# Routed expert units of a two-layer mixer kernel: groups of 2, 4, 5, 4, 1 token tiles in place of 4, 4, 4, 4, and each group's units spread evenly over its slots

## The chip, the cores and the metric

The kernel runs on one core of one Trainium2 chip. Its time is device microseconds of one execution. TensorE (PE) multiplies matrices and overlaps loading its weights (PEld); VectorE (DVE), ScalarE (ACT) and GpSimd (POOL) do elementwise work; SyncE (SP) issues most transfers and computes nothing. Each engine takes its instructions in program order, and they meet through semaphores.

## What is computed

Activations of 8 x 1024 tokens with 128 channels pass two layers, each between two layer norms and with a residual. The first is a recurrent mixer with 16 heads; the second is a mixture of 8 experts, of which each token takes two, beside one expert that all tokens share. Cut to what matters:

```python
x = x + _layernorm(rwkv_mixer(_layernorm(x)))
xf = _layernorm(x)                                        # 8192 tokens x 128
shared = new_gelu(xf @ Wfc_s + bfc_s) @ Wproj_s + bproj_s # hidden 512
topk_p, topk_i = top_k(softmax(xf @ Wr), 2)               # 8 experts, 2 per token
for e in range(8):
    h = new_gelu(xf @ Wfc[e] + bfc[e]) @ Wproj[e] + bproj[e]
    routed = routed + h * gate[:, e:e + 1]
x = x + _layernorm(shared + routed)
```

## The kernel before

The tokens are cut into 16 **tiles** of 512. The program is one long list of some 375 **slots** (`for z in SLOTS`, on every engine). Tile t enters at slot 16t, and stage s of it stands at slot 16t + s, so a new tile enters every 16 slots and about four tiles are under way at once. The constants `Z_...` are the stages: 15 to 24 the recurrent part (eight steps p of `a_kv` on POOL, `a_toep` on PE, `a_prod` on DVE), 26 to 28 the group norm on DVE (`g_chain`, `g_yn`), 44 the router's logits, 45 to 47 routing and ranks on DVE, 54 to 57 `scatter`. A slot has no fixed length: it lasts until the engines have passed it.

The expert work is cut into **units** of 512 rows. A unit that starts at m takes slots 4m to 4m+3 for its first product (`fc`, PE, then `gelu`, ACT), 4m+4 to 4m+7 for the second (`proj`, PE), slot 4m+8 for `evict` (ACT) and 4m+9 for `y_store` (SP). There is one **shared** unit ("S", u) per tile, at m = 4u + 11, and there are **routed** units ("X", g, i). So a stretch from one shared unit to the next is 16 slots, has room for three routed units besides, and I call it a **period**.

Routed units work on **groups** of tiles. For each tile POOL scatters the token rows into a DRAM buffer sorted by expert (`scatter`, eight indirect transfers). After the group's last tile DVE builds a table of blocks (`blocks(g)`, at that tile's slot 47), and units of four blocks of 128 rows can start. The number of units of a group is fixed for the worst case of padding: 10 for four tiles. SP loads a unit's rows transposed (`x_load`, four transposing transfers, into one of three buffers), and stores its result (`y_store`, four transfers). When the group's last unit is stored, POOL **gathers** each tile's rows back (`gather`, eight indirect transfers), SP fetches the shared part (`c_acc`), DVE adds them (`combine`), ACT squares (`f_sq`), POOL takes the inverse root (`f_rs`), DVE writes the result (`f_out`), SP stores it (`f_store`).

`schedule()` places the units; the tables `FC_AT`, `PROJ_AT`, `EVICT_AT`, `LOAD_AT`, `STORE_AT`, and `GATH_AT`, `COMB_AT`, `FSQ_AT`, `FRS_AT`, `OUT_AT` for the rest, follow from it:

```python
for k, n in enumerate(X_NO):                       # k counts routed units
    z = 16 * LAST[g] + Z_SCAT + 5
    put(LOAD_AT, max(z, 4 * UNIT_M[X_NO[k - 2]] + 1) if k >= 2 else z, k)
...
    ready = 4 * UNIT_M[X_NO[XU0[g] + XUNITS[g] - 1]] + 10
    if 16 * step + 9 < ZTAIL:
        gathers = [16 * step + 9 + i for i in range(4)]
    else:
        tail = max(ready, gathers[-1] + 1, done[-2] + 1)
        gathers = [tail + i for i in range(4)]
        spots = (tail, tail + 6, tail + 7, tail + 8, tail + 9)
```

Before, the units stand so (m of the routed ones; the shared are at 11, 15, ... 71): group 0 at 28-30, 32-34, 36-38, 40; group 1 at 44-46, 48-50, 52-54, 56; group 2 at 60-62, 64-66, 68-70, 72; group 3 at 76 to 85. Nothing stands at 12 to 26 except shared units, nor at 41, 42, 57, 58, 73, 74, 75. I call the stretch behind the last shared unit (m = 71, slot 284) the **tail**.

In SP's order, slot for slot: `a_xT`, `x_load`, `y_store`, `b_xT`, `c_acc`, `f_store`. `x_load(k)` waits until the unit three before it has passed its first product; `y_store` waits for the eviction; `evict(n)` waits until the unit two before it has been stored.

Of the kernel before, what the change touches and what calls it, by code (L numbers as in the profile page):

```python
# [39 lines left out]

GROUP = (4, 4, 4, 4)
GROUPS = len(GROUP)
FIRST = [sum(GROUP[:g]) for g in range(GROUPS)]
GROUP_OF = [g for g in range(GROUPS) for _ in range(GROUP[g])]
BLK = 4
CAP = [n * TOK for n in GROUP]
XUNITS = [-(-((2 * cap + E * (P - 1)) // P) // BLK) for cap in CAP]
# [3 lines left out]
BLKMAX = max(NBLK)  # L53
LAST = [FIRST[g] + GROUP[g] - 1 for g in range(GROUPS)]

# [7 lines left out]
Z_SCAT = 54  # L63
# [6 lines left out]

def schedule():
    at = {4 * u + Z_LG // 4: ("S", u) for u in range(TILES)}
    free = 0
    for g in range(GROUPS):
        m = max(free, 4 * LAST[g] + (Z_SCAT + 10) // 4)
        for i in range(XUNITS[g]):
            while m in at:
                m += 1
            at[m] = ("X", g, i)
            m += 1  # L80
        free = m
    return at


UNIT_AT = schedule()
UNITS = [UNIT_AT[m] for m in sorted(UNIT_AT)]
UNIT_M = sorted(UNIT_AT)
# [9 lines left out]
for k, n in enumerate(X_NO):  # L97
    g = UNITS[n][1]
# [6 lines left out]
for u in range(TILES):  # L105
    g = GROUP_OF[u]
    for i in range(4):
        put(SCAT_AT, 16 * u + Z_SCAT + (i if u + 1 < TILES else i // 2), (u, i))
    ready = 4 * UNIT_M[X_NO[XU0[g] + XUNITS[g] - 1]] + 10
    step = max(step + 1, -(-(ready - 9) // 16))  # L110
    if 16 * step + 9 < ZTAIL:
        gathers = [16 * step + 9 + i for i in range(4)]
        spots = (16 * step + 6, 16 * step + 25, 16 * step + 26, 16 * step + 27, 16 * step + 30)
# [4 lines that stand above are left out]
# [22 lines left out]
def build(nc, x, maa_k, maa_v, maa_r, maa_g, decay, faaaa, wr, wk, wv, wg, wo, ln_w, ln_b,  # L140
          wfc_s, bfc_s, wproj_s, bproj_s, w_router, wfc, bfc, wproj, bproj, out):
    ctx = ExitStack()
    with ctx:
# [94 lines left out]
        def one_row(name, n, dt=F32):  # L238
# [31 lines left out]

        s = {n: sem(n) for n in (
            "params_in rest_in br_in w_in0 w_in1 w_row0 w_row1 x_in0 x_in1 x_in2 x_in3 x_in4 x_in5 x_in6 x_in7 x_in8 "
            "out_done0 out_done1 zsrc zfill0 zfill1 zfill2 zfill3 const pool_set setup_t setup_ev set_d set_a set_p toep_e toep_m toep_d "
            "wmix wa_ev late_t late_ev late_lo r_sub br_zero br_n br_hi "
            "w_sub w_hi w_sc w_sum w_mean w_pr w_lo "
            "a_st a_mv a_ve a_rs a_nmr a_xn a_xh a_xl a_xT0 a_xT1 a_edge a_p a_ev a_g a_kr a_rT_ps a_KV_ps a_rT a_kvm a_stt "
# [1197 lines left out]
```

How the kernel before makes its waits and increments, by code:

```python
        def past(eng, name, value):  # L298
            if value > 0:
                eng.wait_ge(s[name], value)
# [31 lines left out]
        @block.sync  # L332
# [11 lines left out]
            sp.dma_start(woraw, wo).then_inc(s["params_in"], 16)  # L344
            sp.dma_start(xd[:, 0, Q:2 * Q, :], xv[:, 0, Q:2 * Q, :]).then_inc(s["x_in1"], 16)
            sp.dma_start(wrt[:, :], w_router).then_inc(s["rest_in"], 16)
            sp.dma_start(wrtb[:, :], w_router[C - 1:C, :].rearrange("a c -> (a c)").partition_broadcast(P))\
              .then_inc(s["rest_in"], 16)
            sp.wait_ge(s["br_zero"], 1)
            for r in (0, 32):
                sp.dma_start(bprow[r:r + 1, 0:C], bproj_s.rearrange("(a c) -> a c", a=1)).then_inc(s["br_in"], 16)
# [3 lines left out]
            def w_load(i):  # L355
                e = E if i == 0 else i - 1
                if i >= 2:
                    sp.wait_ge(s["w_lo"], i - 1)
                    sp.wait_ge(s["w_pr"], J * (i - 1))
                sp.dma_start(w_fc[i % 2], wfc[e] if e < E else wfc_s).then_inc(s[f"w_in{i % 2}"], 16)
                src = wfc[e] if e < E else wfc_s
                sp.dma_start(w_last[i % 2][:, :], src[C - 1:C, :].rearrange("a c -> (a c)").partition_broadcast(P))\
                  .then_inc(s[f"w_in{i % 2}"], 16)
                src = wproj[e] if e < E else wproj_s
                sp.dma_start(w_pr[i % 2].rearrange("p (j c) -> p j c", c=C), src.rearrange("(j p) c -> p j c", p=P))\
                  .then_inc(s[f"w_in{i % 2}"], 16)
```

## Time and profile before

| | us |
|---|---|
| median of 3 runs | 980.37 (978.08 to 981.25) |
| the profiled execution, its own time | 977.32 |
| its span, first to last instruction | 975.5 |
| PE busy | 758.9 (78%) |
| DVE busy | 588.1 (60%) |
| POOL busy | 528.8 (54%) |
| ACT busy | 421.1 (43%) |

Mean granted TensorE clock: 0.906 of full speed. The busy shares are means over three stages that behave differently: the first third, in which few units run; the middle; and the tail. The times of the stages are read from the stretches between shared units.

### The profile page before, as it was taken

How to read it: one execution, taken by the hardware profiler on the slowest of the kernel's cores; microseconds unless marked ns; L12 is line 12 of the kernel's file. 1: busy time of each engine (PE TensorE's matmuls, PEld its weight loads, DVE VectorE, ACT ScalarE, POOL GpSimd, SP SyncE). 2: the span in 40 equal slices, each digit the busy share in tenths (PEclk: the TensorE clock that was granted, in tenths of full speed). 3: DMA queues.
4: the chain of work that ended last, by engine and by line, in shares of the span. 5: the costliest groups of instructions: out<-in, count | busy, mean ns of one | idle time of the engine just before them, and what ended most of it. 6: DMA issues, size and time to landing. Idle time of an engine off the chain costs nothing.

```text
span 975.5 us, 20015 instructions
## 1 busy us (share of the span) xinstructions
PE 758.9 (78%) x5900; PEld 589.5 (60%) x5900; DVE 588.1 (60%) x1757; ACT 421.1 (43%) x1043; POOL 528.8 (54%) x594
## 2 busy tenths in 40 slices
PE   1457567787879999998999999879998995998400
PEld 1234354554648787876778787747776884877300
DVE  3376796997887565669847595977585331121022
ACT  3635655434254545454544545353634542443111
POOL 4356455646456353437384757476756476461273
PEclk9987797896889999999999999998998997999855
DMA  6988969412022222302141414042514334253231
GB/s 190 298 288 284 287 248 339 129 34 55 20 58 71 61 64 58 77 24 68 41 121 33 119 45 108 25 108 48 118 41 113 82 105 125 72 141 105 67 89 45
DMA packets 168058, 107.36 MB, mean 110 GB/s; under 512 B 91779, under 2 KB 142091, under 8 KB 167958
## 3 DMA queue, kind: packets, MB, share of 16 engines
q1 hardware_dynamic: 159766, 89.29, 32.0%
q0 software_dynamic: 8192, 16.79, 6.5%
q8 instruction: 56, 0.92, 0.4%
q14 instruction: 44, 0.36, 0.1%
HBM read 24.22 MB, written 62.91 MB: 89 GB/s over the span
## 4 chain that ended last, share of the span: by engine, by line
PE 39%; DVE 18%; SPq 18%; issue 10%; DMA 5%; POOL 5%; ACT 4%; POOLq 0%; DVEq 0%; ACTq 0%
PE bank L1211 37%; SPq L415 9%; POOL yg L604 3%; DMA xTt<-xhl 3%; DVE prod L895 2%; SPq L429 2%; DVE y L905 2%; SPq L394 2%; SPq L378 2%; DVE gtm L930 2%; DMA yg<-in_L_ffn_bfc 1%; DVE dl L983 1%; DVE gsq L927 1%; SPq L385 1%; DVE xha L864 1%
## 5 line engine op out<-in xcount | busy, mean ns | idle before, releaser
L1211 PE MATMUL bank<-wexp,hid 128*128 (+1 forms) x1792 | 262.2, 290 | 0.0
L1211 PEld LDWEIGHTS bank<-wexp,hid 128*128 128x128 f32 x1792 | 219.3, 193 | 15.4
L725 ACT ACTIVATE hid<-bank 128x512 f32<-128x512 f32 x224 | 131.7, 595 | 177.1 <-PE bank L1211 172.2
L1211 PE MATMUL bank<-kv,toep 128*128 128x256 f32 x512 | 144.0, 408 | 30.3 <-DVE prod L895 12.1
L604 POOL DMA_INDIRECT yg<-rows,slots x128 | 125.2, 978 | 60.0 <-issue 36.2
L1211 PE MATMUL bank<-xX,wexp 128*128 128x128 f16 x1920 | 138.5, 221 | 14.5 <-DMA xX<-rows 11.3
L563 POOL TENSOR_TENSOR kv<-rkv 128x512 f32<-128x512 f32 x128 | 135.8, 1075 | 20.3 <-PE bank L1211 20.1
L587 POOL DMA_INDIRECT rows<-xhl,slots x128 | 126.2, 986 | 37.6 <-issue 36.8
L1211 PEld LDWEIGHTS bank<-xX,wexp 128*128 x1920 | 123.9, 99 | 20.9 <-issue 16.6
L1211 PEld LDWEIGHTS bank<-kv,toep 128*128 128x128 f32 x512 | 94.1, 201 | 49.1 <-issue 27.1
L895 DVE TENSOR_TENSOR prod<-bank,rkv 128x512 f32<-128x512 f32 x128 | 87.2, 681 | 26.9 <-PE bank L1211 26.7
L1086 DVE SCALAR_TENSOR_TENSOR acc<-yg,gk,acc 128x128 f32<-128x128 f32 x128 | 34.9, 344 | 86.3 <-DMA yg<-rows,slots 52.4
L904 DVE TENSOR_REDUCE y<-prod 128x32 f32<-128x256 f32 x128 | 79.1, 618 | 5.4
L1211 PE MATMUL bank<-xTt,wexp 128*128 128x512 f16 x192 | 58.4, 417 | 29.1 <-DMA xTt<-xhl 26.0
L905 DVE TENSOR_REDUCE y<-prod 128x32 f32<-128x256 f32 x128 | 77.7, 607 | 0.0
L1211 PE MATMUL bank<-wa_lo,xta 128*128 128x384 f16 x128 | 47.1, 368 | 34.8 <-DMA xta<-xha 21.0
L1211 PE MATMUL bank<-wa_hi,xta 128*128 128x384 f16 x256 | 71.7, 366 | 0.0
L731 ACT ACTIVATE yw<-bank 128x512 f32<-128x512 f32 x56 | 33.4, 597 | 70.0 <-PE bank L1211 61.3
L523 POOL TENSOR_SCALAR ave<-amv 128x4 f32<-128x4 f32 x16 | 3.1, 191 | 101.9 <-DVE amv L854 101.6
L1211 PE MATMUL bank<-wexp,onesr 64*128 (+1 forms) x224 | 50.9, 227 | 6.3 <-ACT yw L731 4.6
L648 ACT ACTIVATE rkv<-bank 128x384 f32<-128x384 f32 x64 | 30.7, 487 | 55.6 <-PE bank L1211 55.1
L1211 PEld LDWEIGHTS bank<-wexp,onesr 64*128 64x128 f16 x224 | 20.7, 93 | 54.2 <-issue 44.0
(183 smaller groups left out, 1078.5 us busy)
## 6 DMA issues: line engine op xcount, KB each, us to landing
rows<-ob SPq DMA_DIRECT2D x136, 256.0 KB, 3.9
rows<-yw SPq DMA_DIRECT2D x160, 64.0 KB
shared<-yw SPq DMA_DIRECT2D x64, 64.0 KB
acc<-shared SPq DMA_DIRECT2D x16, 256.0 KB
out<-ob SPq DMA_DIRECT2D x16, 256.0 KB, 2.4
xres<-in_L_attn_x SPq DMA_DIRECT2D x7, 512.0 KB, 7.2
xX<-rows SPq DMA_TRANSPOSE x160
yg<-in_L_ffn_Wfc SPq DMA_DIRECT2D x8, 256.0 KB, 2.7
```

Source lines behind the costliest of these rows:

```text
L415: sp.dma_start_transpose(dst[:, b], rows_of[g][bass.ds(v, P), :].bitcast(F16))\
L563: pool.tensor_tensor(kv[n % 3][:, :].rearrange("p (f n m) -> p f n m", n=N, m=N), k.unsqueeze(3).to_broadcast([P, 2 * Q, N, N]), v.unsquee ...
L587: pool.indirect_dma_start(out=rows_of[g].bitcast(F16), out_offset=bass.IndirectOffsetOnAxis(ap=slots[:, 2 * Q * u + i:2 * Q * u + i + 1], ...
L604: pool.indirect_dma_start(out=yg[u % 2][:, P * i:P * (i + 1)], out_offset=None, in_=rows_of[g], in_offset=bass.IndirectOffsetOnAxis(ap=slo ...
L648: return act.activation(o, i, ACT.Copy, scale=scale)
L725: act.activation(hid[:, n % 2, j, :], bkF[j % 2][:, :], ACT.Gelu_apprx_tanh, scale=FC_DESCALE)\
L731: act.activation(yw[n % 2][:, :], bkP[:, :], ACT.Copy, scale=PROJ_DESCALE).then_inc(s["y_ev"], 1)
L895: dve.tensor_tensor(prod[n % 2][:, :].rearrange("p (f n m) -> p f n m", n=N, m=N), bkT[n % 2][:, :].rearrange("p (f n m) -> p f n m", n=N, ...
L904: dve.tensor_reduce(y4[:, 2 * p], p5[:, 0], AX.X, ALU.add)
L905: dve.tensor_reduce(y4[:, 2 * p + 1], p5[:, 1], AX.X, ALU.add).then_inc(s["a_red"], 1)
L1086: dve.scalar_tensor_tensor(out=a, in0=yg[u % 2][:, (Q * k + q) * P:(Q * k + q + 1) * P], scalar=gk[:, 2 * Q * u + Q * k + q:2 * Q * u + Q ...
L1211: return pe.matmul(o, lhsT, rhs, start=start, stop=stop, **k)
```

## The change

`GROUP` becomes (2, 4, 5, 4, 1). The units per group become 6, 10, 12, 10, 4: 42 routed units in place of 40. `schedule()` no longer puts a group's units into the first free places. It counts the free places from where the group is ready to where the next is, and spreads the units evenly over them; where there are fewer places than units it fills them one after another. One semaphore more is named.

```diff
-GROUP = (4, 4, 4, 4)
+GROUP = (2, 4, 5, 4, 1)
...
 def schedule():
     at = {4 * u + Z_LG // 4: ("S", u) for u in range(TILES)}
-    free = 0
+    ready = [4 * LAST[g] + (Z_SCAT + 10) // 4 for g in range(GROUPS)]
+    end = ready[-1] + sum(XUNITS)
+    first = 0
     for g in range(GROUPS):
-        m = max(free, 4 * LAST[g] + (Z_SCAT + 10) // 4)
-        for i in range(XUNITS[g]):
-            while m in at:
-                m += 1
-            at[m] = ("X", g, i)
-            m += 1
-        free = m
+        first = max(first, ready[g])
+        spots = [m for m in range(first, end) if m not in at]
+
+        room = sum(m < ready[g + 1] for m in spots) if g + 1 < GROUPS else 0
+        n = XUNITS[g]
+        for i in range(n):
+            first = spots[i * room // n if room > n else i]
+            at[first] = ("X", g, i)
+        first += 1
     return at
```

The routed units then stand at m = 20, 22, 25, 28, 30, 33 (group 0); 36, 37, 40, 41, 44, 45, 48, 49, 52, 53 (group 1); 56-58, 60-62, 64-66, 68-70 (group 2); 72 to 81 (group 3, tiles 11 to 14); 82 to 85 (group 4, tile 15). `blocks(g)` runs at tiles 1, 5, 10, 14, 15 in place of 3, 7, 11, 15. In the tail, `gather` stands at slots 297 (tile 6), 303 (7), 319 (8), 323 (9), 329 (10), 334 (11), 339 (12), 344 (13), 349 (14), 354 (15); before, at 297 (7), 303 (8), 319 (9), 323 (10), 329 (11), 350 (12), 354 (13), 360 (14), 364 (15). The last `f_store` moves from slot 373 to slot 363.

The first place is ACT, in slots 152 to 156, from the first copy of the mixer's products of one tile (`rkv`) to its gate (`gT`). Before, a third routed unit's activations (`hid`) stand between the copies:

```order
L648 ACTIVATE rkv<-bank5 128x48x8
L725 ACTIVATE hid<-bank0 128x512
L648 ACTIVATE rkv<-bank7 128x48x8
L689 ACTIVATE sq<-y 128x512
L725 ACTIVATE hid<-bank1 128x512
L648 ACTIVATE rkv<-bank5 128x48x8
L725 ACTIVATE hid<-bank0 128x512
L648 ACTIVATE rkv<-bank7 128x48x8
L725 ACTIVATE hid<-bank1 128x512
L731 ACTIVATE yw0<-bank2 128x512
L679 ACT_TABLE_LOAD
L679 ACTIVATE gT1<-bank5 128x512
```

After, at the same place (the lines have moved down by four):

```order
L652 ACTIVATE rkv<-bank5 128x48x8
L652 ACTIVATE rkv<-bank7 128x48x8
L693 ACTIVATE sq<-y 128x512
L652 ACTIVATE rkv<-bank5 128x48x8
L652 ACTIVATE rkv<-bank7 128x48x8
L735 ACTIVATE yw0<-bank2 128x512
L683 ACT_TABLE_LOAD
L683 ACTIVATE gT1<-bank5 128x512
```

The four `hid` rows of the third unit are gone from this period: it has two routed units now.

The second place is SP, from the last tile's transposition `b_xT(15)` (slot 281, `xTt`). Before, the next things are a store of a routed unit of group 2 and an `f_store`, and no load stands there:

```order
L402 DMA_TRANSPOSE xTt<-xhl 128x8x128
L385 TENSOR_LOAD tbl
L386 ISA
L429 ISA
L429 DMA rows<-yw 128x128
L429 ISA
L429 DMA rows<-yw 128x128
L429 ISA
L429 DMA rows<-yw 128x128
L429 ISA
L429 DMA rows<-yw 128x128
L440 DMA out<-ob 128x4x128
```

After, the first two loads of group 3 (the unit at m = 72 and the one at 73; one is shown) come first:

```order
L406 DMA_TRANSPOSE xTt<-xhl 128x8x128
L389 TENSOR_LOAD tbl
L390 ISA
L419 DMA_TRANSPOSE xX<-rows 128x2x128
L419 ISA
L419 DMA_TRANSPOSE xX<-rows 128x2x128
L419 ISA
L419 DMA_TRANSPOSE xX<-rows 128x2x128
L419 ISA
L419 DMA_TRANSPOSE xX<-rows 128x2x128
```

So SP's row of loads for the tail begins 16 slots earlier, at slot 283 in place of 299, and is 14 loads long in place of 10.

The third place is POOL at the program's end: gathers (`yg`) and inverse roots (`fve`, `frs`). Before, the first row here is the whole gathers of tiles 12 and 13, and the other two `yg` rows are those of tiles 14 and 15:

```order
L604 DMA yg<-rows,slots 128x128 x16
L523 TENSOR_SCALAR fve<-fss 128x4
L525 TENSOR_TENSOR frs<-fve,neghalf 128x4
L604 DMA yg<-rows,slots 128x128 x4
L523 TENSOR_SCALAR fve<-fss 128x4
L525 TENSOR_TENSOR frs<-fve,neghalf 128x4
L604 DMA yg<-rows,slots 128x128 x12
L523 TENSOR_SCALAR fve<-fss 128x4
L525 TENSOR_TENSOR frs<-fve,neghalf 128x4
L523 TENSOR_SCALAR fve<-fss 128x4
L525 TENSOR_TENSOR frs<-fve,neghalf 128x4
```

After, each tile's last two transfers stand behind the root of the tile before; the rows are the end of tile 12's and the gathers of 13, 14 and 15:

```order
L608 DMA yg<-rows,slots 128x128 x8
L527 TENSOR_SCALAR fve<-fss 128x4
L529 TENSOR_TENSOR frs<-fve,neghalf 128x4
L608 DMA yg<-rows,slots 128x128 x8
L527 TENSOR_SCALAR fve<-fss 128x4
L529 TENSOR_TENSOR frs<-fve,neghalf 128x4
L608 DMA yg<-rows,slots 128x128 x8
L527 TENSOR_SCALAR fve<-fss 128x4
L529 TENSOR_TENSOR frs<-fve,neghalf 128x4
L608 DMA yg<-rows,slots 128x128 x2
L527 TENSOR_SCALAR fve<-fss 128x4
L529 TENSOR_TENSOR frs<-fve,neghalf 128x4
```

In POOL's order the root of tile u now stands before the last part of the gather of tile u + 1, and five tiles (11 to 15) wait for the stores of groups 3 and 4 where four (12 to 15) waited for group 3.

## Rows read from the trace of the kernel before

**Rows 1.** The profile page: span.

```profile
span 975.5 us, 20015 instructions
```

**Rows 2.** Stretches between first activations of shared units: length, then columns named.

```profile
core 0: us, PE busy (x) PEld busy (x) DVE busy (x) ACT busy (x) POOL busy (x), PEclk, DMA share, GB/s
121.20:281.00 159.80, 118.55 (x628) 79.94 (x628) 136.79 (x369) 69.55 (x169) 92.19 (x102) 0.84 0.41 133
202.60:236.90 34.30, 27.98 (x153) 18.44 (x153) 29.00 (x82) 15.55 (x36) 19.88 (x23) 0.85 0.16 40
...
281.00:422.90 141.90, 138.79 (x1201) 112.65 (x1202) 90.68 (x298) 71.27 (x149) 65.76 (x73) 0.99 0.26 63
422.90:465.40 42.50, 37.66 (x272) 28.02 (x270) 35.23 (x88) 18.95 (x40) 22.40 (x25) 0.96 0.19 49
465.40:609.10 143.70, 138.99 (x1201) 112.82 (x1202) 99.47 (x319) 73.52 (x165) 86.18 (x95) 0.99 0.32 78
609.10:653.30 44.20, 38.29 (x277) 28.48 (x274) 39.66 (x118) 20.12 (x49) 27.13 (x30) 0.96 0.25 65
653.30:753.00 99.70, 86.28 (x743) 70.61 (x744) 66.72 (x185) 42.46 (x103) 66.95 (x71) 0.95 0.35 82
753.00:788.30 35.30, 35.19 (x337) 29.74 (x334) 9.97 (x52) 17.17 (x44) 16.13 (x19) 0.93 0.32 86
```

**Rows 3.** Timeline of ACT: first activations of units at m = 71 and 72.

```profile
788.27 0.60 ACT L725 ACTIVATE hid<-bank 128x512 f32<-128x512 f32 x1
...
796.27 0.60 ACT L725 ACTIVATE hid<-bank 128x512 f32<-128x512 f32 x1
```

**Rows 4.** Timeline of all engines at 458 us: start, length, engine, line.

```profile
458.34 5.77 DVE L930 TENSOR_TENSOR gtm<-gsq,gve 128x64 f32<-128x64 f32 x1
458.91 1.05 POOL L549 TENSOR_TENSOR kend<-rkv,wend 128x512 f32<-128x512 f32 x1
...
460.92 2.08 POOL L563 TENSOR_TENSOR kv<-rkv 128x512 f32<-128x512 f32 x2
```

**Rows 5.** Timeline of POOL in a full period with a gather.

```profile
536.32 1.09 POOL L587 DMA_INDIRECT rows<-xhl,slots  x1 [0.17 <-issue]
...
546.61 0.99 POOL L604 DMA_INDIRECT yg<-rows,slots  x1 [0.30 <-issue]
...
560.09 1.06 POOL L549 TENSOR_TENSOR kend<-rkv,wend 128x512 f32<-128x512 f32 x1
```

**Rows 6.** Timeline of PE behind the first block table.

```profile
250.06 2.05 PE L1211 MATMUL bank<-kv,toep 128*128 128x256 f32 x4 [3.30 <-DVE tbl L1073]
```

**Rows 7.** Timeline of SP's queue in the tail; xX loads, yw stores.

```profile
783.25 1.24 SPq L402 DMA_TRANSPOSE xTt<-xhl  x1
788.38 1.89 SPq L429 DMA_DIRECT2D rows<-yw  x4
...
858.89 5.41 SPq L415 DMA_TRANSPOSE xX<-rows  x4
...
868.19 5.12 SPq L415 DMA_TRANSPOSE xX<-rows  x4
...
877.29 5.12 SPq L415 DMA_TRANSPOSE xX<-rows  x4
...
888.02 5.12 SPq L415 DMA_TRANSPOSE xX<-rows  x4
893.79 5.78 SPq L429 DMA_DIRECT2D rows<-yw  x8
```

**Rows 8.** Timeline of POOL: first gather of tile 12, of tile 15.

```profile
917.33 1.05 POOL L604 DMA_INDIRECT yg<-rows,slots  x1 [22.65 <-DMA rows<-yw]
...
950.68 0.94 POOL L604 DMA_INDIRECT yg<-rows,slots  x1 [0.30 <-issue]
```

**Rows 9.** Timeline of ACT in the tail: an eviction, a square.

```profile
887.48 0.60 ACT L731 ACTIVATE yw<-bank 128x512 f32<-128x512 f32 x1 [2.77 <-DMA rows<-yw]
891.93 0.31 ACT L741 ACTIVATE ob<-acc 128x128 f32<-128x128 f32 x1 [3.85 <-DVE acc L1086]
```

More of the change, by code:

```diff
@@ L272, in build @@
             "params_in rest_in br_in w_in0 w_in1 w_row0 w_row1 x_in0 x_in1 x_in2 x_in3 x_in4 x_in5 x_in6 x_in7 x_in8 "
-            "out_done0 out_done1 zsrc zfill0 zfill1 zfill2 zfill3 const pool_set setup_t setup_ev set_d set_a set_p toep_e toep_m toep_d "
+            "out_done0 out_done1 zsrc zfill0 zfill1 zfill2 zfill3 zfill4 const pool_set setup_t setup_ev set_d set_a set_p toep_e toep_m toep_d "
             "wmix wa_ev late_t late_ev late_lo r_sub br_zero br_n br_hi "
```

## The prediction

> **What bounds the kernel now.** I read the page for the span [rows 1], then looked up in ACT's timeline where each unit's first `gelu` stands, and took these times as the edges of stretches [rows 2]. That gives the length of each period. Three regimes are to be seen.
>
> Periods without routed units: four take 159.8 us, 39.95 each, the shortest 34.3 [rows 2]. PE is busy 118.55 of 159.8 us, DVE 136.79: neither is full. Here the tile's chain from engine to engine sets the pace. Full periods, with three routed units: 141.9 us for three and 143.7 for three, 47.3 and 47.9 each, with PE busy 138.79 and 138.99 us [rows 2]. Here PE is the bound. Periods with one routed unit take 42.5 and 44.2 us, with PE busy 37.66 and 38.29 [rows 2]. So the first unit costs 3.4 us more than none (43.35 less 39.95), and two more cost another 4.25 us. Units that stand in a period are cheap.
>
> In the tail PE looks full, but SP is behind. The chain of waits passes there through SP's transposing loads again and again. The queue's rows show it issuing without a hole: from 868.19 to 877.29, 9.10 us, from 877.29 to 888.02, 10.73 us, from 858.89 to 868.19, 9.30 us, each for one unit's load, one store and one or two small transfers [rows 7]. PE's own pace is 8.0 us per unit (788.27 to 796.27) [rows 3]. That SP falls behind is also seen in ACT: an eviction waits 2.77 us for a store of the unit two before it, and a square 3.85 us for the combination [rows 9], of which the shared part was issued late.
>
> At the end POOL is the bound: gathers of tile 12 start at 917.33, behind a wait of 22.65 us for stores, those of tile 15 at 950.68, and the span ends at 975.5 [rows 1, 8]. So a tile's gather costs 11.1 us (33.35 / 3), and from the first of four to the end it is 58.2 us.
>
> **The body, up to the last shared unit (788.27).** From S0 to S15 the time is 788.3 - 121.2 = 667.1 us. After the change the fifteen periods hold 0, 0, 2, 1, 2, 1, 2, 2, 2, 2, 2, 3, 3, 3, 3 routed units: 28, where there were 30.
>
> - Zero units, two periods: unchanged but for the first block table, which moves here. When DVE built a table, PE waited 3.30 us for it [rows 6]. The first two periods take 159.8 / 2 = 79.9 at the mean, and 81.4 as the stretches before 202.6 have it (202.6 - 121.2). With 4 us for the table: 85.4.
> - One unit, two periods: 43 each, 86. The 43.35 measured, less a table that both of those held and one of these holds.
> - Two units, seven periods. No such period is in the trace. Its bounds are the periods with one (42.5) and with three (47.9) [rows 2]. PE's work gives 37.98 + (46.3 - 37.98) / 2 = 42.1 us, under the chain's own time, so PE alone does not hold it. Two of the seven have a gather too. There POOL goes from its scatter at 536.32 to `kend` at 560.09, 23.8 us, of which the gather is 13.5 (546.61 to 560.09) [rows 5]; I take 47.5 for these two, as in full periods, since POOL holds them, and 44 for the other five, nearer to the one-unit row. 315 together, 45 at the mean.
> - Three units, four periods: 44.2 becomes 48 with two more units; 99.7 for the next two becomes 96, since their first now follows a full period and not an emptier one; the last is 35.3 as before [rows 2]. 179.3.
>
> Sum 85.4 + 86 + 315 + 179.3 = 665.7, against 667.1: **-1.4 us**. With all seven at 43: -15. With all at 47.5: +16. The units move out of full periods, which get shorter, into early ones, which get longer; there are two fewer in the body, and the tail has the rest.
>
> One thing speaks for the low end. At 458.34 DVE's `gtm` lasts 5.77 us, beside POOL's row of `kend`, `rpow` and `kv` from 458.91 [rows 4]. DVE is held there until POOL's row ends. Most periods without a third unit hold such a wait once, so I keep it in; without it a two-unit period is some 42 us.
>
> The Trainium skill, SBUF — State Buffer, section "SBUF: two separate sides", says that VectorE and GpSimd lock a shared pair of ports, for the whole instruction of the one that has it. By that a wait would end with one POOL instruction, at most 1.1 us here, where this row lasts across five. By the rule the two-unit periods would come out near 42, as in the second rival below; I go by the row.
>
> **The tail.** SP's queue must now load 14 units and store 13 (at m = 69, 70, 71 and 72 to 81) before the last store of group 3, on which the gather of tile 11 waits, with ten small transfers among them. It starts behind `b_xT(15)`, at 784.5 [rows 7]. A load takes 5.12 to 5.41 us and, with the registers, 5.77 to the next thing (888.02 to 893.79) [rows 7]. A pair of load and store, less 0.45 us for each small transfer beside it, is 8.65, 8.85 and 9.85: mean 9.1. So 13 x 9.1 + 5.8 + 10 x 0.45 = 128.6 us: the last store is issued at 913.1, and with 1.5 us to land the gather of tile 11 starts at 914.6. PE would be there sooner: it doesn't set the pace. Before, the first of four gathers started at 917.33; now the first of five starts 2.7 us sooner, and the fifth costs 11.1 us: **+8.4 us**. The roots now stand ahead of each next tile's last two transfers; before, they stood among the gathers too, so I keep 11.1 us per tile.
>
> Group 4 holds tile 15 alone, but that helps nothing here: POOL has five tiles to gather behind SP's late store, and tile 15's own units are done before its turn comes. Bounds: at the fastest stores seen, 1.89 us for four [rows 7], a pair is 8.3 us and the tail -2. At 9.85 per pair it is +18. The load of the first unit comes ahead of two stores that evictions wait for; there is room of some 7 slots for them. The table for tile 15 makes DVE wait for a store of group 2, at slot 287: nothing of DVE's stands behind it until slot 297, so I cost it at nothing; if that store were later than slot 297, `combine(5)` and a `gelu` behind it would wait.
>
> **The sum.** 975.5 - 1.4 + 8.4 = 982.5 us span. The execution's own time is 1.8 above its span: 984.3. The median of the runs lies 3.05 above this execution (980.37 and 977.32): **987 us**, +0.7%.
>
> **The rivals.**
>
> *PE sets the tail's pace.* If SP keeps up, units follow at 8.0 to 8.3 us; the one at m = 81 starts at 796.3 + 9 x 8.3 = 871, its store lands some 20 us later, at 891, and the tail is 891 - 917 + 11 = -15. For it: PE is nearly full there. Against it: SP's rows have no hole. With the body: 980.4 - 1.4 - 15 = 964 us, faster. It decides where a pair takes less than 8.3 us. Chance 0.13.
>
> *Two-unit periods are as short as one-unit ones,* 42.5 us, the DVE waits falling away: seven times 2.5 us less, body -19, tail +8.4, in all 970 us. For it: PE's 42.1 us, and a higher granted clock (0.84 without routed units, 0.99 in full periods [rows 2]). From 43.6 us per period down the whole comes out faster. Chance 0.15.
>
> *Two-unit periods cost as much as full ones,* POOL or the chain holding them: body +16, tail +8.4, in all 1005 us. For it: the full periods' 47.3 includes hardly any DVE wait, and gathers alone take 13.5 us of POOL. Chance 0.12.
>
> *The change does nothing:* body and tail both even, 980 us. Chance 0.1.
>
> The forecast itself has 0.5; its own range is 979 to 996.
>
> **Numbers.** A measurement of this kernel tells 0.3% (3 us) from no change. Faster: 0.13 + 0.15 = 0.28. Same: 0.1, and 0.08 from the forecast's low end, 0.18. Slower: the forecast's other 0.42, and 0.12, 0.54. The range takes in the second rival and reaches up to the first and the third: 966 to 1004, with 0.2 left out.
>
> **What would show it.** The stretch from the first `gelu` of unit m = 71 to the end grows from 187.2 us to some 196. SP's queue has no hole from 784 on. The gather of tile 11 starts some 126 us behind that `gelu`, and five gathers follow 11 us apart. Two-unit periods take 44 to 47 us, with PE busy 42. Wrong it would be if SP waited in the tail, if the gather of tile 11 came within 110 us, or if the two-unit periods came out at 42 or less.

## The result, and the profile after

| | us, median (lowest to highest) | ratio to before, 95% interval |
|---|---|---|
| before, beside it | 979.82 (978.08 to 981.25) | |
| after | 956.19 (953.83 to 962.61) | 0.977 (0.974 to 0.980) |

The change makes the kernel 2.3% faster. The prediction said 987 us, 0.7% slower, within 966 to 1004: the sign was wrong, and the time lies 10 us below the range. The profiled execution took 956.41 us.

The page of the changed kernel, its span and granted clock:

```profile
span 954.7 us, 20550 instructions
...
PEclk9987797889999999999999999999999999989655
```

Its stretches between first activations of shared units (S0 is tile 0's), in the columns of [rows 2]:

```profile
core 0: us, PE busy (x) PEld busy (x) DVE busy (x) ACT busy (x) POOL busy (x), PEclk, DMA share, GB/s
125.70:162.40 36.70, 26.77 (x152) 17.87 (x152) 29.85 (x77) 22.83 (x66) 23.71 (x27) 0.86 0.81 287
162.40:209.20 46.80, 30.97 (x164) 20.89 (x164) 42.12 (x119) 15.50 (x36) 25.93 (x29) 0.82 0.54 184
209.20:285.10 75.90, 71.78 (x567) 56.11 (x567) 60.28 (x191) 39.20 (x85) 43.49 (x48) 1.00 0.26 62
285.10:363.60 78.50, 73.40 (x569) 57.54 (x569) 64.06 (x198) 39.18 (x85) 44.38 (x49) 0.98 0.17 46
363.60:405.30 41.70, 39.48 (x324) 31.12 (x324) 29.86 (x93) 21.31 (x46) 26.96 (x30) 1.00 0.45 95
405.30:447.60 42.30, 39.74 (x327) 31.33 (x327) 34.55 (x105) 22.34 (x52) 28.26 (x33) 1.00 0.30 71
447.60:493.20 45.60, 42.11 (x325) 32.48 (x325) 37.51 (x104) 22.44 (x54) 28.20 (x32) 0.93 0.27 62
493.20:534.00 40.80, 39.56 (x327) 31.37 (x327) 31.01 (x99) 21.23 (x45) 22.16 (x25) 1.00 0.25 66
534.00:579.20 45.20, 41.11 (x326) 32.39 (x326) 33.19 (x106) 21.28 (x45) 22.14 (x25) 0.96 0.16 42
579.20:719.70 140.50, 132.00 (x1154) 108.00 (x1155) 95.95 (x276) 66.48 (x153) 86.64 (x94) 0.99 0.32 80
719.70:756.60 36.90, 34.73 (x334) 29.46 (x332) 12.87 (x64) 17.05 (x43) 16.72 (x20) 0.95 0.30 82
756.60:954.70 198.10, 134.19 (x1274) 115.25 (x1270) 42.98 (x173) 57.76 (x165) 103.28 (x114) 0.83 0.40 101
```

The first two rows are the empty periods, the next two rows hold two periods each with 2, 1, 2, 1 units, then come five periods of two units, three and one of three units, and the tail. The span went from 975.5 to 954.7: S0 stands 4.5 us later, S0 to S15 takes 630.9 us and not 667.1 (-36.2), and the tail 198.1 and not 187.2 (+10.9). No run ties the 4.5 us at the start to the change: in the others S0 stands between 121.8 and 125.2, with the new groups and with the old.

Cut where the routed units compare, the 36.2 us come from here (before by S0, S2, S6, S11, S15 at 121.2, 202.6, 376.1, 609.1, 788.3 us):

| stretch | before: routed units, us | after: routed units, us | difference |
|---|---|---|---|
| S0 to S2 | 0, 81.4 | 0, 83.5 | +2.1 |
| S2 to S6 | 6, 173.5 | 6, 154.4 | -19.1 |
| S6 to S11 | 13, 233.0 | 10, 215.6 | -17.4 |
| S11 to S15 | 10, 179.2 | 12, 177.4 | -1.8 |

S2 to S6 carries the same six units either way; before they stood in two full periods behind two empty ones, now they are spread 2, 1, 2, 1, and 19 us are gone. TensorE's granted clock is 1.00 there (0.98 in the second row), where the empty periods of before had 0.83 to 0.85.

S11 to S15 gains 1.8 us with two units more. Before, the period from S12 took 52.9 us, and PE stood still in it for `kend`, which POOL made late:

```profile
PE bank L1211 <- POOL kend L549: 6.0, 1, 6.0
```

(us in total, times, longest.) After, that period takes 47.4 us and has no such wait. The experiments come back to it.

(The prediction counted 30 units in the body before; there are 29, since the one at m = 72 stands behind S15. No term rests on it.)

SP's queue at the end of group 3's stores, and POOL beside it, answer to [rows 7] and [rows 8]. SP (start, length):

```profile
752.90 11.18 SPq L419 DMA_TRANSPOSE xX<-rows  x8
...
862.66 5.57 SPq L419 DMA_TRANSPOSE xX<-rows  x4
868.89 1.88 SPq L433 DMA_DIRECT2D rows<-yw  x4
...
872.32 5.69 SPq L419 DMA_TRANSPOSE xX<-rows  x4
878.67 1.90 SPq L433 DMA_DIRECT2D rows<-yw  x4
```

POOL, the first gathers of tiles 11 and 12:

```profile
882.02 0.95 POOL L608 DMA_INDIRECT yg<-rows,slots  x1 [15.59 <-DMA rows<-yw]
...
893.53 0.96 POOL L608 DMA_INDIRECT yg<-rows,slots  x1 [0.30 <-issue]
```

SP again issues almost without a hole: from 752 to 881 us it waits 1.7 us in all. Its last store of group 3 has been issued at 880.6, and at 882.02 POOL's gather of tile 11 is let go.

### The profile page after: what moved, and what is told of

Its sections match the earlier page's. It is cut to its first block, busy times and chain, and to the rows that moved or that the text cites. A ratio compares the mean times of both kernels' runs of the same rounds, so it can differ in the third digit from the quotient of the medians.

```text
span 954.7 us, 20550 instructions
## 1 busy us (share of the span) xinstructions
PE 764.3 (80%) x6068; PEld 599.1 (63%) x6068; DVE 585.0 (61%) x1769; ACT 426.4 (45%) x1053; POOL 530.4 (56%) x594
## 4 chain that ended last, share of the span: by engine, by line
PE 47%; SPq 14%; DVE 13%; issue 9%; POOL 6%; DMA 6%; ACT 4%; POOLq 0%; ACTq 0%; DVEq 0%
PE bank L1215 46%; SPq L419 7%; POOL yg L608 4%; DMA xTt<-xhl 3%; SPq L433 2%; DMA yg<-in_L_ffn_bfc 2%; DVE prod L899 2%; DVE y L909 2%; SPq L398 1%; SPq L382 1%; DVE xha L868 1%; SPq L389 1%; DVE y L908 1%; DVE gtm L934 1%; DVE asg L998 1%
## 5 line engine op out<-in xcount | busy, mean ns | idle before, releaser
L1215 PE MATMUL bank<-wexp,hid 128*128 (+1 forms) x1856 | 276.1, 293 | 0.0
L1215 PEld LDWEIGHTS bank<-wexp,hid 128*128 128x128 f32 x1856 | 231.2, 196 | 16.2 <-issue 0.2
L729 ACT ACTIVATE hid<-bank 128x512 f32<-128x512 f32 x232 | 136.1, 595 | 181.5 <-PE bank L1215 175.9
L1215 PE MATMUL bank<-xX,wexp 128*128 128x128 f16 x2016 | 146.9, 221 | 15.6 <-ACT hid L729 12.8
L608 POOL DMA_INDIRECT yg<-rows,slots x128 | 125.3, 979 | 58.7 <-issue 37.2
L1215 PEld LDWEIGHTS bank<-xX,wexp 128*128 x2016 | 130.2, 98 | 26.2 <-issue 19.2
L1215 PE MATMUL bank<-xTt,wexp 128*128 128x512 f16 x192 | 56.2, 404 | 30.7 <-DMA xTt<-xhl 19.7
L1090 DVE SCALAR_TENSOR_TENSOR acc<-yg,gk,acc 128x128 f32<-128x128 f32 x128 | 35.0, 346 | 72.0 <-DMA acc<-shared 47.9
L1215 PE MATMUL bank<-wa_lo,xta 128*128 128x384 f16 x128 | 45.3, 354 | 31.7 <-DMA xta<-xha 20.7
L1215 PE MATMUL bank<-wa_hi,xta 128*128 128x384 f16 x256 | 68.4, 352 | 0.0
L1215 PE MATMUL bank<-wexp,onesr 64*128 (+1 forms) x232 | 53.1, 229 | 11.1 <-ACT yw L735 5.7
L1098 DVE SCALAR_TENSOR_TENSOR ob<-acc,frs,xres 128x128 f32<-128x128 f32 x64 | 18.2, 347 | 59.4 <-POOL frs L529 59.4
```

Of the source, the lines that this page charges most:

```text
L608: pool.indirect_dma_start(out=yg[u % 2][:, P * i:P * (i + 1)], out_offset=None, in_=rows_of[g], in_offset=bass.IndirectOffsetOnAxis(ap=slo ...
L729: act.activation(hid[:, n % 2, j, :], bkF[j % 2][:, :], ACT.Gelu_apprx_tanh, scale=FC_DESCALE)\
L1090: dve.scalar_tensor_tensor(out=a, in0=yg[u % 2][:, (Q * k + q) * P:(Q * k + q + 1) * P], scalar=gk[:, 2 * Q * u + Q * k + q:2 * Q * u + Q ...
L1215: return pe.matmul(o, lhsT, rhs, start=start, stop=stop, **k)
```

## The experiments

Each kernel was timed beside the kernel before, on the same chip. A period's length is from the first activation of one shared unit to that of the next; "units" below are routed units.

**Each part by itself: the spreading.** The new `schedule()` with the old groups.

```diff
-GROUP = (2, 4, 5, 4, 1)
+GROUP = (4, 4, 4, 4)
```

> The new even spreading alone, on the old groups of 4, 4, 4, 4. Three units move from the tail's side into places that were empty, and the full periods of the middle stay mostly full (3, 3, 2, 2 or 3 routed units per period). Theory A (the gain comes from units leaving full periods for nearly empty ones, which needs small first groups): the gain is small, 968 to 980 us, and each period that goes from three units to two shortens by 5 to 7 us. Theory B (the gain comes from the spreading as such, whatever the groups): 958 us or less. The tail from the last shared unit on stays near 187 us by both, or 5 us longer, since three units more stand right behind it and SP has them to load.

Measured: 972.95 us (966.0 to 980.71), ratio 0.990 (0.987 to 0.992), in which its two longest executions, 980.5 and 980.71, are left out. Body 653.2, tail 196.7, 9.5 us longer and not 0 to 5. The whole fits theory A, but not the reason given for it. The units stand 3, 2, 3, 2 to a period there, and the periods from S4 take 47.5, 44.3, 43.6 and 46.2 us. So the two-unit ones (44.3, 46.2) aren't short here, and one of the three-unit ones (43.6) is. A unit in a period's last place (m = 30, say) has its second product only behind the next shared unit, so half of it is worked off in the next period: by work each of these holds some 2.5 units. PE is busy 131.32 of the 135.5 us of the first three:

```profile
283.10:418.60 135.50, 131.32 (x1117) 105.63 (x1118) 90.71 (x296) 68.72 (x145) 67.33 (x73) 0.99 0.27 63
```

**The groups alone:** the new groups with the old `schedule()`, which packs. Units then stand at m = 20-22, 24-26, 36-38 and so on.

```diff
+    free = 0
     for g in range(GROUPS):
+        m = max(free, 4 * LAST[g] + (Z_SCAT + 10) // 4)
+        for i in range(XUNITS[g]):
+            while m in at:
+                m += 1
+            at[m] = ("X", g, i)
+            m += 1
+        free = m
```

> The new groups of 2, 4, 5, 4, 1 alone, each group's units packed into its first free places as before. Theory A (a third unit in a period costs 6 to 10 us, the first two nearly nothing): the body is longer than with spreading, since three early periods are full again while others stand empty: 965 to 975 us. Theory B (only the sum of units moved out of the tail and into the early part counts, not their places): within 3 us of the changed kernel, 956 us. The tail is the changed kernel's by both, 198 us from the last shared unit's first activation to the end.

Measured: 997.64 us (995.39 to 998.68), ratio 1.016 (1.012 to 1.021): slower, and far above both theories (965 to 975, and 956). Body 674.8, tail 196.4. The stretches of S1 to S2, S2 to S4 (six units), S4 to S6 (none), S6 to S7, S10 to S11 and S11 to S12:

```profile
core 0: us, PE busy (x) PEld busy (x) DVE busy (x) ACT busy (x) POOL busy (x), PEclk, DMA share, GB/s
161.60:208.20 46.60, 31.01 (x164) 20.88 (x164) 41.89 (x116) 15.52 (x36) 25.90 (x29) 0.82 0.54 187
208.20:299.60 91.40, 90.34 (x789) 73.02 (x789) 58.90 (x194) 47.09 (x98) 43.07 (x48) 1.00 0.25 61
299.60:380.90 81.30, 61.40 (x349) 43.27 (x348) 62.51 (x197) 32.78 (x79) 49.30 (x54) 0.87 0.18 50
380.90:436.20 55.30, 44.83 (x381) 35.90 (x379) 33.40 (x117) 24.43 (x58) 36.40 (x40) 0.91 0.28 71
573.00:609.80 36.80, 27.47 (x157) 19.02 (x157) 30.42 (x94) 15.58 (x36) 18.63 (x22) 0.91 0.17 46
609.80:663.80 54.00, 46.27 (x383) 36.89 (x382) 33.33 (x111) 24.32 (x57) 37.20 (x41) 0.91 0.34 82
```

The same six units, on the same four periods S2 to S6, take 91.4 + 81.3 = 172.7 us packed and 154.4 spread. In the packed half PE is busy 90.34 of 91.40 us; in the empty half it is idle for 20 us. So neither part alone is the gain: the groups alone lose 1.6%, the spreading alone wins 1.0%, and with the new groups the spreading is worth 4%. A second cost appears, which the prediction had only as two full periods falling from 99.7 to 96 us, without the wait behind it: the full periods from S6 and S11, each behind an empty one in whose last part a gather begins, take 54 to 55 us and not 47. Being behind an empty one is not enough: from S2, with no gather near it, the full period takes 44.4 us. PE's longest wait in the last of these rows:

```profile
PE bank L1211 <- POOL kend L549: 7.0, 1, 7.0
```

In the period from S6 it is 9.2 us. I come back to it below.

**Do one or two units' products cost anything in an empty period?** The kernel before, with PE products that feed nothing at m = 20, 22, 24, 26, of a unit's shape and waiting as a unit's do; no loads, no activations, no stores.

```diff
+FILL = (20, 22, 24, 26)
...
+                if z // 4 in FILL:
+                    filler_fc(z, z % 4)
...
+                if z // 4 - 1 in FILL:
+                    filler_proj(z, z % 4)
```

> The kernel before, with matrix products of no use added on TensorE at the places 20, 22, 24 and 26: as many as two routed units per period have, but no load, no activation, no store. They fill the periods from shared unit 2 to 3 and from 3 to 4, which took 34.3 and 44.1 us at a granted clock of 0.85 and 0.81. Theory A (two units' products fit into the time that TensorE waits for the chain anyway): together 78 to 84 us, granted clock 0.95 or more. If products lengthen the chain as I had forecast: 88 us (44 each). If the higher clock pays for them entirely: 78 or less. The rest of the kernel is unchanged.

Measured, one execution: 978.35 us, body 668.0. The two periods, and the same two of the kernel before:

```profile
204.60:282.50 77.90, 74.66 (x622) 59.19 (x622) 62.91 (x183) 31.26 (x71) 42.21 (x47) 1.00 0.15 37
```

```profile
202.60:281.00 78.40, 60.04 (x313) 40.86 (x313) 66.75 (x186) 31.06 (x71) 42.74 (x48) 0.83 0.14 34
```

Twice as many products (x313 and x622), 14.6 us more of busy PE, and the two periods are not longer. The granted clock is 1.00 and not 0.83. This is one execution, but two others without units there agree with the kernel before: these two periods took 79.2 us in the run with the spreading alone and 79.8 in that of the kernel before with ScalarE's stores. By work the first period holds 1.5 of them (35.4 us long) and the second 2 (42.5 us, with a block table in it; 44.0 before), so that much fits under the chain of the tile for nothing. The 77.9 us lie on the border between theory A (78 to 84) and the case in which the higher clock pays for everything (78 or less), and this run can't part them. By an estimate from 7.4 us per unit at a clock of 1.00, worked out further down, 3.5 units are 26 us of PE. Its busy time rose by 14.6 only, so the tiles' own products took some 11 us less at the higher clock, and the 14.6 us went into time in which PE had been idle.

**Does the place within a period matter?** The changed kernel, group 1 at m = 36, 38, 40, ... in place of 36, 37, 40, 41, ...

```diff
         n = XUNITS[g]
+        if g == 1:
+            spots = [m for m in spots if m % 4 in (0, 2)]
+            room = 0
```

> The changed kernel with group 1's ten units at every other place (36, 38, 40, ... 54) in place of pairs side by side (36, 37, 40, 41, ...). In the changed kernel's trace the two-unit periods with units at places 0 and 2 (group 0) took 36.3 and 37.7 us, those with units at 0 and 1 took 40.8 to 45.6. Theory C (the place within the period matters, since the eight recurrent steps of DVE stand in the first two places): five periods become 3 to 5 us shorter each, 938 to 945 us. Theory D (group 0's periods are shorter because no gather, no combination and no table falls into them): no change, 953 to 958 us.

Measured: 953.92 us (950.26 to 955.99), ratio 0.971 (0.967 to 0.976), against 0.977 (0.974 to 0.980) of the change: the intervals overlap. The whole lies in theory D's range. The five periods took 210.1 us and not 215.6, but the body 631.1 and not 630.9: the last unit, now at m = 54, has its second product behind S11, and the period there takes 48.7 us and not 45.3. The place within a period matters little.

**Does the third unit cost more than the second?** The changed kernel with group 1 alone packed again.

```diff
-            first = spots[i * room // n if room > n else i]
+            first = spots[i * room // n if room > n and g != 1 else i]
```

> The changed kernel, with group 1 alone filled in place by place (m = 36-38, 40-42, 44-46, 48) and not spread over 36 to 53. The five periods from S6 to S11 then hold 3, 3, 3, 1, 0 routed units where they held 2 each; they took 215.6 us in the changed kernel. Theory A (two units stand within what the chain needs anyway, the third costs its whole PE price of 7 to 8 us): three periods at 47 to 48, one at 41, and an empty one at 37 to 45, since the table of group 2 and gathers of group 0 stand in it: 222 to 231, so 7 to 15 us more, the whole some 965 us. Rival B (units cost alike wherever they stand): unchanged, 956. Rival C (a late unit holds up the gathers; filling early helps): a few us less, below 953.

Measured: 972.97 us (964.07 to 974.85), ratio 0.990 (0.986 to 0.994): 17 us over the change, of which 19.3 in the body. S6 to S9 (three full), S9 to S10 (one unit), S10 to S11 (none), S11 to S12 (full):

```profile
366.00:509.10 143.10, 138.33 (x1197) 111.47 (x1198) 97.83 (x299) 73.33 (x165) 84.09 (x93) 0.99 0.30 75
509.10:551.50 42.40, 38.58 (x276) 28.94 (x274) 35.12 (x97) 19.01 (x40) 22.43 (x25) 0.92 0.20 51
551.50:588.70 37.20, 28.54 (x160) 19.95 (x158) 31.22 (x97) 15.58 (x36) 18.70 (x22) 0.86 0.16 45
588.70:645.70 57.00, 47.91 (x383) 37.25 (x382) 33.29 (x110) 24.28 (x57) 40.08 (x44) 0.88 0.40 79
```

The five periods of group 1 take 222.7 us, 7.1 more, at the low edge of theory A's 222 to 231. Rivals B and C fall. Another 11.7 us are in the period that follows (57.0, where the changed kernel has 45.3), which none of the theories had. Packing group 1 has a second effect there: its last unit is stored earlier, so the gather of tile 2 stands at slot 217 in place of 233, at the end of the empty period. PE waits there for `kend`:

```profile
597.05 1.20 PE L1215 MATMUL bank<-rkv,kend 128*128 128x128 f32 x4 [6.92 <-POOL kend L553]
```

and POOL is busy with a scatter and, behind it, a gather, until `kend` can come:

```profile
584.83 0.95 POOL L591 DMA_INDIRECT rows<-xhl,slots  x1 [0.30 <-issue]
586.09 0.99 POOL L608 DMA_INDIRECT yg<-rows,slots  x1 [0.30 <-issue]
...
594.88 0.94 POOL L608 DMA_INDIRECT yg<-rows,slots  x1 [0.30 <-issue]
595.85 1.05 POOL L553 TENSOR_TENSOR kend<-rkv,wend 128x512 f32<-128x512 f32 x1
```

In the granted clock one sees the rest: 0.88 over this period at 47.91 us of busy PE. So an empty period isn't only a waste of some 9 us of PE (28.54 busy of 37.2). It ends before POOL's gather does, the next `kend` is asked for while POOL still gathers, PE stands still for 7 to 9 us, and its clock falls towards the lower of its two levels, 1.2 GHz: 0.68 of full speed is the mean over the first 10.2 us of this period in the kernel with the groups alone, 1.00 from 630 us on:

```profile
609.80:620.00 10.20, 3.04 (x15) 2.22 (x14) 1.96 (x18) 2.29 (x5) 8.66 (x9) 0.68 0.39 90
...
630.00:640.00 10.00, 10.00 (x89) 8.40 (x89) 9.48 (x25) 4.55 (x9) 5.12 (x7) 1.00 0.21 28
```

That the order of these events is cause and effect is read from the waits, and fits two other periods: that from S12 of the kernel before, behind a period with one unit and with a gather across its edge (6.0 us of wait), and that from S2 above, with no gather. No run moved the gather alone.

**Is SP the tail's bound?** The changed kernel, with the stores of the 18 routed units at m = 68 and later issued by ScalarE behind their `evict`.

```diff
+        def by_act(n):
+            return UNITS[n][0] == "X" and UNIT_M[n] >= 68
...
             def y_store(n):
+                if by_act(n):
+                    return
...
+                if by_act(n):
+                    act.wait_ge(s["y_ev"], n + 1)
+                    for b, v in enumerate(vs):
+                        act.dma_start(rows_of[g][bass.ds(v, P), :], yw[n % 2][:, qs(b)])\
+                           .then_inc(s[f"y_st{n % 2}"], 16)
```

> The changed kernel with the stores of all routed units from m = 68 on issued by ScalarE right behind their eviction, in place of SyncE: 18 units, four transfers each. Theory E (SyncE's queue sets the pace of the tail and so the start of tile 11's gather): the loads alone are 5.8 us per unit, under TensorE's 8.2; the gather of tile 11 starts 105 to 112 us behind the last shared unit's first activation in place of 125, and the tail is 175 to 185 us in place of 198. The whole: 934 to 944 us. Theory F (GpSimd's five gathers and the activations that wait for them bound the tail, whoever stores): no change, 953 to 959 us.

Measured: 940.63 us (938.69 to 942.48), ratio 0.958 (0.955 to 0.961). This is theory E; its tail (175 to 185) and gather (105 to 112 us behind S15) came slightly below their ranges. The tail is 174.7 us (198.1), the body 640.8 (630.9). ScalarE pays for the issue of four transfers what SP paid:

```profile
861.67 2.25 ACTq L750 DMA_DIRECT2D rows<-yw  x4
...
870.06 1.82 ACTq L750 DMA_DIRECT2D rows<-yw  x4
```

and POOL's gather of tile 11 starts here at 866.29, 102 us behind S15, having waited 1.70 us where the changed kernel has 125.4 us and 15.59:

```profile
866.29 0.95 POOL L613 DMA_INDIRECT yg<-rows,slots  x1 [1.70 <-DMA rows<-yw]
```

**The same in the kernel before.** The same edit on the old groups and the old order.

> The kernel before with the stores of its routed units from m = 68 on issued by ScalarE. Theory E: the tail of 187 us has ten units that follow at 9.1 us in its second half; at 8.2 it is 8 to 14 us shorter (173 to 179 us). Theory F: 185 us or more. The body is unchanged.

Measured, one execution: 977.24 us, 2 us under the shortest execution of the kernel before beside it; tail 177.8 (187.2), as theory E has it, body 674.6 (667.1), where no change was expected. The tail gives 9.4 us; the body takes 7.5, of which 4.3 in its last period (39.6 and 35.3), where the stores of m = 68 to 70 are ScalarE's. The tail gives less than the changed kernel's 23.4 us; it has ten units to load there and not fourteen.

**Other groups.** Groups of 2, 4, 4, 4, 2, so 10 units where group 2 had 12, and 6 where group 4 had 4. This one by itself, and with ScalarE's stores.

```diff
-GROUP = (2, 4, 5, 4, 1)
+GROUP = (2, 4, 4, 4, 2)
```

> The changed kernel with groups of 2, 4, 4, 4, 2 tiles: again 42 routed units, but group 3 (tiles 10 to 13) is stored three units earlier, and only two tiles wait for the last group. By the sum of SyncE's work a unit costs 9.1 us of its queue, so group 3's last store comes 27 us earlier, and six gathers in place of five follow it. If the chain of gathers bounds the end, the tail is 10 to 16 us shorter (182 to 188 us); group 4's last store then comes late for tile 14's gather and takes some of it back: 186 to 192. The body has two periods more with three units and two fewer with two: 5 to 10 us longer. The whole: 950 to 960 us.

Measured: 953.39 us (951.26 to 961.05), ratio 0.970 (0.967 to 0.973); the profiled execution has body 655.7, tail 179.9 (it is the slowest of the five, 961.05 us). The whole lies in the expected 950 to 960, but by luck: the body is 24.8 us longer and not 5 to 10, and the tail 6 to 12 us shorter than the 186 to 192 expected.

> Groups of 2, 4, 4, 4, 2 and the stores from m = 68 on by ScalarE together. If SyncE's queue is the bound of the tail (theory E), units follow each other at TensorE's 8.2 us, group 3's last store comes some 80 us behind the last shared unit, and what bounds is then group 4's last unit: tail 165 to 178 us, the whole 928 to 942 us. If GpSimd bounds it (theory F): as e6.

Measured: 942.45 us (940.5 to 949.39), ratio 0.960 (0.957 to 0.963), just above the expected 928 to 942; body 654.2, tail 170.5. Units moved from the tail into full periods of the body cost there about what the tail gives back: with these groups the body is 24.8 us longer and the tail 18.2 us shorter, and with ScalarE's stores nothing is left to choose between the two.

**The best of it together.** Group 1 at every other place, and ScalarE's stores from m = 72 on only (`UNIT_M[n] >= 72` in the line above).

> The changed kernel with two edits put together: group 1 at every other place, as in the run with m = 36, 38, ..., and ScalarE issuing the stores of the 14 routed units at m = 72 and later (from m = 68 in the run before: 18 units). If ScalarE's issuing in the body was what made the body 10 us longer in that run (640.8 against 630.9), the body comes back to 631 and the tail stays at 175 to 179: 807 to 811 us span, that is 932 to 936 us for the kernel. If the body's 10 us were not from the stores, it stays at 940. If the four units at m = 68 to 70 held SyncE's queue back, the tail is some 5 us longer: 938.

Measured: 930.21 us (927.12 to 936.69), ratio 0.950 (0.944 to 0.956), 2.7% below the change, 2 us below the expected 932 to 936, and the fastest kernel here. Body and tail:

```profile
122.10:748.70 626.60, 573.78 (x4563) 450.98 (x4564) 472.63 (x1424) 307.74 (x700) 370.17 (x403) 0.96 0.32 90
748.70:927.80 179.10, 129.29 (x1275) 109.99 (x1270) 42.70 (x173) 57.05 (x165) 102.10 (x113) 0.88 0.45 112
```

SP's loads in the tail now have holes between them:

```profile
823.29 5.12 SPq L425 DMA_TRANSPOSE xX<-rows  x4
...
831.25 5.11 SPq L425 DMA_TRANSPOSE xX<-rows  x4
...
840.70 5.11 SPq L425 DMA_TRANSPOSE xX<-rows  x4
845.93 0.51 SPq L447 DMA_DIRECT2D acc<-shared  x1
...
849.32 5.10 SPq L425 DMA_TRANSPOSE xX<-rows  x4
```

Units follow one another at 8.4 us (ScalarE's stores at 824.31, 832.71, 841.11, 849.51), PE's own pace of [rows 3] within half a microsecond. The body's 10 us did go. About half of them lay in the last period, where the first version has the stores of m = 68 to 70 on ScalarE (42.1 us; 37.0 in the changed kernel, 38.3 here); the rest lay in single periods that differ by 1 to 5 us between executions, and no run says why.

## Why the prediction was wrong, step by step

**The tail: right.** The prediction had 128.6 us for SP from `b_xT(15)` to the last store of group 3, its gather 126 us behind S15, five gathers 11 us apart, and a tail of some 196 us. Measured: 752.0 to 880.6, 128.6 us; 125.4 us; 11.5 us apart; 198.1. The rival by which PE sets the pace fell, since SP had next to no hole. ScalarE's stores confirm the mechanism and not only the number: with SP relieved, the gather comes 102 to 106 us behind S15, and the tail falls by 19 to 23 us.

**Periods with two units: the step that failed.** "315 together, 45 at the mean"; measured 289.6, 41.4 at the mean. From S0 to S15 the forecast had 665.7 us and the trace has 630.9; these periods are 25.4 of the 34.8 us between them. Their price came out too high because its lower bound, the row with one unit, held more than one unit. The sum by kinds of two-unit period:

| | forecast | measured |
|---|---|---|
| with a gather, two | 95 | 84.0 |
| at S2 and S4, two | 88 | 74.0 |
| the other three | 132 | 131.6 |

Three of my choices stand behind it.

First, I counted units where they start and not where they are worked. The one-unit periods of [rows 2], 42.5 and 44.2 us, follow full ones, so they hold 1.5 units of work, and both have a block table besides. The prediction gave a table 4 us in the empty periods and took off 0.7 us for one here. The early periods of the changed kernel, with 2, 1, 2, 1 units at places that leave half a unit over, hold 1.5 each too, and take 37.7, 38.2, 36.3 and 42.2 us, the last with a table. So 42.5 was no chain's bound for one unit. Less the prediction's own 4 us for a table it is 38.5, as the 38.2 of S3; by an estimate on the line from there (1.5 units of work) to 47.9 (three), a period with two has 41.6. The shortest period without units, 34.3 us, stood in [rows 2] too.

Second, "PE's work gives 42.1 us". With the work counted rightly and the clock at 1.00, PE's busy time follows one line: 35.7 to 36.0 us at 1.5 units (S2 to S4), 39.5 to 39.7 at 2 (S6, S7, S9), 47.0 at 3 (S12). That is 7.4 us per unit, on 24.8 for the rest. My interpolation took 37.98 for one unit where it was 1.5, at a granted clock of 0.96; on the line two units are 39.6. And the periods come within 1.2 to 2.7 us of that floor where neither a table nor a hold of 5.8 us is in them (40.8, 41.7, 42.3). The first one and a half units are free: the two periods from S4, one with a table, take 78.5 us with 1.5 units of work each, and the two from S2 of before, one with a table, 78.4 with none. Each further unit costs about 7.4 us. How much of the free part is idle time, and how much the higher clock, no run parts. The prediction's "units that stand in a period are cheap" held for the former only: packing leaves the free places of the early periods empty and pays the full price for the third unit later. The run with useless products shows the first half of this, the run with group 1 packed the second.

Third, the DVE hold. "Most periods without a third unit hold such a wait once, so I keep it in." After, of the nine periods S2 to S10 two hold one of more than 2 us:

```profile
404.67 4.02 DVE L987 TENSOR_TENSOR dl<-top 128x4 f32<-128x4 f32 x1
```

```profile
447.79 5.83 DVE L998 TENSOR_TENSOR asg<-oh 128x32 f16<-128x32 f32 x1
```

The first reaches over into the period from S7 (42.3 us), the second stands in that from S8, the dearest two-unit period without a table (45.6 us). But the hold isn't shown to be what makes it dear: in the last experiment, with two units of work and no hold there, the same period takes 45.2 us. And the period from S2 of the kernel before, 34.3 us without a hold, took 32.9 in two other runs of the old groups that have one of 5.4 us in it. So the hold was priced too high as well as counted too often. In itself it is as it was in [rows 4], 5.8 us over six of POOL's instructions. The Trainium skill, SBUF — State Buffer, section "SBUF: two separate sides", has the lock end with one instruction. By that rule I would have come out at 42 us per period, near the 41.4 measured, but for a reason that the trace doesn't bear out.

**POOL's gather in a two-unit period: costed too high.** "47.5 for these two, since POOL holds them": they took 41.7 and 42.3. PE's longest wait there was 1.4 us, and none was for `kend`. Where the period with the gather was empty, PE waited 6.0 to 9.2 us for `kend` at the start of the next. I had set one price for something that depends on what else the period holds.

**Periods with three units, one, none.** Forecast 179.3, 86 and 85.4; measured 177.4, 80.4 and 83.5. Of the first, the two periods from S12 have 95.2 us where the forecast had 96: right, and for its reason. The one-unit term (S3 38.2, S5 42.2) has the same error as above.

**The rivals.** "PE sets the tail's pace", 964 us, is nearest in the number, by luck: it has the tail 15 us shorter, and the tail grew by 10.9. "As short as one-unit ones, 42.5", 970 us, is right in sign and, for the periods, nearly in size (41.4 at the mean), and 14 us too high. It had 0.15. What it lacked was that the chain's own time is lower still, so that the early periods could go to 36 us. The others fell: two-unit periods far from full ones' price, and neither body nor tail even.

## What to carry to other kernels

Where work is put beside a chain of stages, count it where it is executed, not where it starts, and price the pieces apart: nothing up to the chain's own time, the engine's whole pace beyond it (here 0 and 7.4 us). Take the chain's own time from the shortest row, and subtract from the others what else they hold (a table, a hold, work left over) before you call one of them a bound. When a queue has no hole, add up its issues one by one; that sum came out to the microsecond (128.6), and moving a part of them to an engine with idle time gave two thirds as much again as the change.

## What the runs showed of the hardware

Adding products that feed nothing raised TensorE's granted clock over two periods from 0.83 to 1.00 and didn't make them longer (78.40 and 77.90 us).

A DVE instruction that else takes 0.2 us took 5.8 us beside a row of six POOL instructions that followed one another without a gap, both before (458.34) and after (447.79).

Four stores of 128 x 128 took 1.8 to 3.4 us of the issuing engine's time in the tail, on ScalarE as on SyncE (1.82 to 3.37 in the last experiment, 1.88 to 3.42 in the changed kernel), and four transposing loads 5.1 to 6.0 us of SyncE's. The last store of group 3 had been issued at 880.6 us, and the gather that waited for it began at 882.02.
